# Second linear attention: scores one block later, comparisons two blocks later, one of each behind every residual addition

### What is the reference?

```python
# linear attention (third sublayer): output projection, then the residual
out = jnp.einsum('bhnd,bhde->bhne', Q, KV) * Z
x = x + (jnp.einsum('bnm,dm->bnd', out, Wo) + bo)

# the fourth sublayer works on the 256 tokens with the highest scores
h = _layernorm(x)
scores = jnp.einsum('btd,d->bt', h, w_router)
_, idx = jax.lax.top_k(scores, 256)
idx = jnp.sort(idx, axis=-1)
...                      # attention and MLP on h[idx]
output = h.at[b, idx].set(gated)
x = x + output
```

### Which lines change?

`on_scalar` stays (0, 4, 8, 0): four comparisons of block 1 and eight of block 2 are ScalarE's.

```diff
     def comparisons(n):
-        return ([("act" if u < on_scalar[n] else "dve", u, n * BW, (n + 1) * BW, False) for u in range(n * BT)] +
-                [("dve", u, u * P, (n + 1) * BW, True) for u in range(n * BT, (n + 1) * BT - 1)])
+        return ([("dve", u, u * P, (n + 1) * BW, True) for u in range(n * BT, (n + 1) * BT - 1)] +
+                [("act" if u < on_scalar[n] else "dve", u, n * BW, (n + 1) * BW, False) for u in range(n * BT)])
 # sync: store_bases(n) holds the loop that stood here
-                for i in range(BT):
-                    t = n * BT + i
-                    sp.wait_ge(s["base_out"], t + 1)
-                    sp.dma_start(io["out"][t * P:(t + 1) * P, :], base[:, t % 2, :]).then_inc(k.base_in[t % 2], 16)
+                if n < 2:
+                    store_bases(n)
+            store_bases(2)
+            store_bases(3)
 # gpsimd
             def bases(n):
+                pool.wait_ge(s["score_out"], min(n + 2, NB) * BT if n >= 2 else (n + 1) * BT)
                 for i in range(BT):
                     t = n * BT + i
-                    pool.wait_ge(s["norm_out"], t + 1)
...
                     pool.wait_ge(s["ln_stats"], n)
+                    if n >= 2:
+                        pool.wait_ge(s["norm_out"], (n - 1) * BT)
 # scalar (compare now takes its items as an argument)
             for n in range(NB):
+                if n == NB - 1:
+                    compare(1, numbered(1, "act")[0:2])
                 norm(n)
                 diagonals(n)
-                if n:
-                    compare(n - 1)
+            compare(1, numbered(1, "act")[2:])
+            compare(2, numbered(2, "act"))
 # tensor, behind the output tile i of block n
-                if n >= 1:
-                    spread(n - 1)
-                if n >= 2:
-                    for engine in ("dve", "act"):
-                        for comparison in numbered(n - 2, engine):
-                            count(engine, *comparison)
+                    if i == 0 and n >= 2:
+                        spread(n - 2)
+                    if i == 2 and n >= 3:
+                        for comparison in numbered(n - 3, "dve"):
+                            count("dve", *comparison)
+            spread(NB - 2)
+            for comparison in numbered(NB - 3, "dve") + numbered(NB - 2, "dve"):
+                count("dve", *comparison)
+            on_act = numbered(NB - 3, "act") + numbered(NB - 2, "act")
+            for comparison in on_act[0:2]:
+                count("act", *comparison)
             spread(NB - 1)
...
 # vector: score(t) is one tile now; within(n, i) is one comparison of block n with itself
 # (for i = 3 the ties and the tile's own comparison, which let ScalarE start on the bank)
+                    if n >= 2:
+                        score((n - 2) * BT + i)
+                    if n >= 3:
+                        within(n - 3, i)
-                if n:
+                if 1 <= n < NB:
                     shifts(n - 1)
-                    score(n - 1)
-                if n >= 2:
-                    compare(n - 2)
-            compare(NB - 1)
+            within(NB - 2, 0)
+            within(NB - 2, 1)
+            shifts(NB - 1)
+            within(NB - 2, 2)
+            within(NB - 2, 3)
+            for i in range(BT):
+                score((NB - 1) * BT + i)
+            for i in range(BT):
+                within(NB - 1, i)
+            for comparison in numbered(NB - 1, "dve")[BT - 1:]:
+                compare(NB - 1, *comparison)
```

More of the change, by code:

```diff
@@ L1573, in _, with store_bases @@
         def _(sp):
+            def store_bases(n):
+                for i in range(BT):
+                    t = n * BT + i
+                    sp.wait_ge(s["base_out"], t + 1)
+                    sp.dma_start(io["out"][t * P:(t + 1) * P, :], base[:, t % 2, :]).then_inc(k.base_in[t % 2], 16)
             sp.dma_start(eps_rows, io["eps_rows"]).then_inc(s["rows_in"], 16)
@@ L1640, in diagonals, with compare @@
                                    scale=rows[:, t, 2 * D:2 * D + 1]).then_inc(s["diagonal_out"], 1)
-            def compare(n):
-                for q, u, start, end, _ in numbered(n, "act"):
+            def compare(n, items):
+                for q, u, start, end, _ in items:
                     act.wait_ge(s["bank_read"], n + 1)
@@ L1725, in _ @@
                         inverses(n + 1, i + 1)
-                if n >= 1:
-                    spread(n - 1)
-                if n >= 2:
-                    for engine in ("dve", "act"):
-                        for comparison in numbered(n - 2, engine):
-                            count(engine, *comparison)
+                    if i == 0 and n >= 2:
[9 more added lines that the diff above has]
+                count("act", *comparison)
             spread(NB - 1)
-            for comparison in numbered(NB - 2, "dve"):
-                count("dve", *comparison)
-            on_act = numbered(NB - 2, "act")
             for j, comparison in enumerate(numbered(NB - 1, "dve")):
                 count("dve", *comparison)
-                if j % 2 and j // 2 < len(on_act):
-                    count("act", *on_act[j // 2])
-            for comparison in on_act[len(numbered(NB - 1, "dve")) // 2:]:
+                if j % 2:
+                    count("act", *on_act[2 + j // 2])
+            for comparison in on_act[2 + len(numbered(NB - 1, "dve")) // 2:]:
                 count("act", *comparison)
@@ L1788, in shifts, with score @@
                                          ALU.mult).then_inc(s["shift_out"], 1)
-            def score(n):
-                if n == 0:
+            def score(t):
+                if t == 0:
                     dve.wait_ge(s["router_in"], 16)
[L1793 to L1813, removed]
+                dve.wait_ge(s["norm_out"], t + 1)
@@ new lines, in score, with compare @@
+                if t:
+                    dve.wait_ge(s["score_out"], t)
+                dve.tensor_tensor_reduce(junk, rows[:, t, D:2 * D], router, 1.0, 0.0, ALU.mult, ALU.add,
+                                         rows[:, t, 2 * D:2 * D + 1]).then_inc(s["score_out"], 1)
+            def compare(n, q, u, start, end, own):
+                if q >= 8:
+                    dve.wait_ge(counted["dve"], q - 7)
+                    dve.wait_ge(compared_out["dve"], q - 7)
+                if own:
+                    ties(u)
+                part = 1 + n - u // BT
+                dve.tensor_scalar(compared["dve"][q % 8][:, 0:end - start], spread_scores[:, start:end],
+                                  rows[:, u, 2 * D:2 * D + 1], 0.0, ALU.is_gt, ALU.add,
+                                  accum_out=higher[:, u, part:part + 1]).then_inc(compared_out["dve"], 1)
@@ L1815, in compare, with within @@
+            def within(n, i):
+                if i == 0:
+                    dve.wait_ge(s["broadcast"], (n + 1) * BT)
+                if i < BT - 1:
+                    compare(n, *numbered(n, "dve")[i])
+                    return
                 u = (n + 1) * BT - 1
@@ L1841, in _ @@
                         quotient(n, i + 1)
-                if n:
-                    shifts(n - 1)
-                    score(n - 1)
-                if n >= 2:
-                    compare(n - 2)
-            compare(NB - 1)
+                    if n >= 2:
[3 more added lines that the diff above has]
+                if 1 <= n < NB:
+                    shifts(n - 1)
+            within(NB - 2, 0)
[5 more added lines that the diff above has]
+                score((NB - 1) * BT + i)
+            for i in range(BT):
+                within(NB - 1, i)
+            for comparison in numbered(NB - 1, "dve")[BT - 1:]:
+                compare(NB - 1, *comparison)
             dve.wait_ge(compared_out["dve"], all_of("dve"))
```

### What did one profiled run look like?

One profiled execution on the slowest core, in us unless ns is written; L12 is line 12 of the kernel. 1 busy time (PEld: TensorE's weight loads), 2 busy tenths in 40 slices (PEclk: granted clock), 3 DMA queues, 4 the chain that ended last, 5 costly groups with the idle time before them and its releaser, 6 DMA issues. The chain is left out here.

```text
span 1141.9 us, 10813 instructions
## 1 busy us (share of the span) xinstructions
PE 1039.8 (91%) x3920; PEld 608.9 (53%) x3920; DVE 469.5 (41%) x974; ACT 260.4 (23%) x551; POOL 187.4 (16%) x240
## 2 busy tenths in 40 slices
PE   7799899999999999999979999998877369898998
PEld 3444444644466677777534444444323258675775
DVE  5585755574122222211153333113566935772001
ACT  2225233520002121111202111111113422442000
POOL 2202111005500000000035634310023310000000
PEclk9899899999999999999999999998889579998999
DMA  9700000213556667676233202000384534222440
GB/s 356 289 1 0 1 1 0 92 67 131 191 183 205 213 223 227 204 215 205 83 106 106 74 8 67 0 1 28 62 270 111 148 112 141 89 93 74 148 148 18
DMA packets 52997, 133.93 MB, mean 117 GB/s; under 512 B 5280, under 2 KB 21920, under 8 KB 50256
## 3 DMA queue, kind: packets, MB, share of 16 engines
q1 hardware_dynamic: 42784, 106.43, 29.9%
q0 software_dynamic: 5664, 18.35, 4.8%
q10 hardware_dynamic: 4496, 8.46, 1.9%
HBM read 95.20 MB, written 38.29 MB: 117 GB/s over the span
## 5 line engine op out<-in xcount | busy, mean ns | idle before, releaser
L746 PE MATMUL ps<-arena 128*128 128x256 f32 x640 | 142.6, 382 | 2.4 <-PEq L186 2.4
L746 PEld LDWEIGHTS ps<-arena 128*128 128x128 f32 x640 | 122.5, 192 | 26.5 <-issue 10.1
L2117 PE MATMUL ps<-arena,xnt 128*128 128x256 f32 x448 | 102.2, 387 | 4.2 <-DVE arena L2264 2.8
L2117 PEld LDWEIGHTS ps<-arena,xnt 128*128 128x128 f32 x448 | 86.6, 195 | 19.7 <-issue 5.8
L1162 PE MATMUL ps<-arena 128*128 128x512 f32 (+1 forms) x192 | 86.5, 600 | 0.0
L1274 POOL DMA_INDIRECT arena<-expert_out,small x32 | 34.7, 1083 | 274.3 <-DMA expert_out<-arena 265.3
L1720 PE MATMUL ps<-arena 128*128 128x512 f32 x128 | 65.9, 671 | 15.1 <-DVE rows L1765 15.1
L1231 DVE TENSOR_TENSOR arena<-ps,arena 128x256 f32<-128x256 f32 x32 | 13.6, 425 | 141.2 <-ACT arena L1188 141.2
L746 PE MATMUL ps<-xnt,arena 128*128 128x512 f32 x160 | 69.7, 592 | 0.0
L463 PE MATMUL ps<-arena,xnt 128*128 128x512 f32 x128 | 58.3, 600 | 2.1 <-DVE arena L662 1.9
L455 PE MATMUL ps<-arena 128*128 128x512 f32 x128 | 57.3, 596 | 1.0 <-ACT arena L384 1.0
(11 more groups left out here) (317 smaller groups left out, 1408.6 us busy)
## 6 DMA issues: line engine op xcount, KB each, us to landing
xnt<-in_chunks_dram SPq DMA_DIRECT2D x48, 512.0 KB, 3.4
arena<-in_w_expert_dram SPq DMA_DIRECT2D x16, 1408.0 KB, 6.2
arena<-in_w_expert_dram SPq DMA_DIRECT2D x16, 768.0 KB, 5.2
rows_kept<-rows SPq DMA_DIRECT2D x4, 2052.0 KB, 12.0
expert_in<-arena SPq DMA_DIRECT2D x1, 8192.0 KB, 33.9
arena<-expert_in SPq DMA_DIRECT2D x64, 128.0 KB, 6.4
expert_out<-arena ACTq DMA_DIRECT2D x16, 512.0 KB, 6.5
out_dram<-arena SPq DMA_DIRECT2D x16, 256.0 KB, 2.0
```

Of the source, the lines that this page charges most:

```text
L746: mm = pe.matmul(out, w[:, j, lo:lo + P], x[:, j, :], start=(j == 0), stop=(j == KT - 1))
L2117: mm = pe.matmul(bank((what, i))[:, hh * SEL:(hh + 1) * SEL], chunk(what, i)[:, j, hh * P:(hh + 1) * P], ht[:, j, :], start=(j == 0), stop ...
```

### What were the times without the change?

| what | value |
|---|---|
| median of 3 runs | 1140.91 us (1139.11 to 1141.25) |
| the profiled execution | 1143.7 us, span 1141.9 us |
| granted TensorE clock, mean | 0.952 of full speed |
| PE busy | 1039.8 us (91%) |
| DVE busy | 469.5 us (41%) |
| ACT busy | 260.4 us (23%) |
| POOL busy | 187.4 us (16%) |

### Did it help?

| | median | runs |
|---|---|---|
| before | 1140.80 us | 1139.11 to 1141.25, 4 runs |
| changed | 1130.02 us | 1128.59 to 1131.54, 4 runs |

A forecast was written before the change was run, and what follows sets the result against it. VectorE's work per addition nearly matches TensorE's; GpSimd's store queue takes much back. Three blocks gain 18 us, 11 after GpSimd's delay, 7 to 8 at the gather: 1133.5 us, range 1125 to 1139.5.

The forecast's parts named there:

- a score and a comparison behind each addition: Residual additions: VectorE's work per addition nearly equals TensorE's 3.4 to 4.7 us a tile, so a block takes about 17 us.
- The wait of VectorE for the reciprocal of block 2: Ahead of shifts(2): GpSimd, in bases(0) until 857, gives the reciprocal at 858; VectorE stands still about 10 us.
- the stretch of additions: Block 0's last addition to block 3's: the last falls near 869, 862 without GpSimd's delay; 11 us gained.
- The tail: Last addition to gather: late base rows end near 907 beside the placement; gather near 910 instead of 917.3, 7 to 8 us gained.
- ScalarE's comparisons: Behind the last addition: two comparisons, the norms, then ten comparisons of 1.33 us, ending near 894.5 instead of 905.3.
- The way to slower: GpSimd's late bases delay reciprocals and gather by over 8 us more than counted; kernel 1144 us; chance of slower 0.05.

### Why was the prediction right?

The prediction forecast 1133.5 us in a range of 1125 to 1139.5; 1130.02 us was measured, against 1140.80 us before. The main cause of the gain is the interleaving: VectorE's scores and comparisons no longer stand as a block between two blocks of residual additions, so TensorE's waits ahead of its output products fell from 15.1 to 1.6 us, and the stretch from the last addition of block 0 to that of block 3 from 69.88 to 56.23 us. It is shown by itself by two kernels that both lack GpSimd's base rows (its additions for the unchosen tokens, and their stores): 1132.78 us with the old order and 1115.54 us with the new one, where the traces show 13.1 us of it in this stage and 3.7 us behind it, at a granted clock of 0.94 and 0.96. In the traces the base rows cost 13.4 us under the new order and 11.0 us under the old, which leaves 10.7 us; the medians differ by 10.8 us.

- That a score and a comparison behind each addition hide in TensorE's time was right. The price was off: 17 us were put on a block, 51 us for three. With the base rows left out three blocks took 48.24 us (16.24, 17.25 and 14.75 us), 16.1 us each, and TensorE was busy for all of it: its work set the pace.
- The wait of VectorE for the reciprocal of block 2 was right in cause and size: 10 us were forecast, 9.03 us were measured. The forecast let it cost 7 us of the stretch; it cost 8.0 us (56.23 against 48.24 us). The cause, a base row waiting for a store that stood behind eight chunk loads, is shown: with the chunk loads moved ahead the wait was 0.51 us and the stretch 7.7 us shorter, while the same move in the kernel before changed nothing that shows (ratio 1.0004, 0.9985 to 1.0022).
- Together the stretch of additions was forecast to gain 11 us (11.8 us by the forecast's own two times, 880.8 and 869) and gained 13.65 us. This term was mis-sized, and it holds most of the 3.5 us by which the kernel beat the forecast: three blocks at 16.1 us instead of 17 are 2.8 us.
- The tail, from the last addition to the gather of the chosen rows, was forecast to give back about 4 us, from late base rows beside the placement, in which VectorE writes sixteen one-hot rows to list the chosen tokens. It gave back 2.95 us (36.49 to 39.44 us). The one-hot rows took 8.40 us instead of 4.29; without the base rows of blocks 2 and 3 they took 4.29 us again and the kernel 1125.94 us. The prediction had ScalarE's comparisons end 25.5 us behind the last addition; they ended 24.4 us behind it. The base rows themselves did not hold the gather: VectorE's last step ended at 899.13 and the gather began 1.25 us later, as in the kernel before.
- The way to slower, more than 8 us of delay beyond those counted, did not occur. But it shows in part once the other wait is gone: with the chunk loads moved ahead alone, the base rows ended last, the gather began 11.3 us behind the chosen tokens, and of the 7.7 us gained in the stretch of additions the tail took back 5.4 us (the kernel took 1126.15 us, 3.9 us less than with the change alone).

The Trainium skill, "SBUF — State Buffer", section "SBUF: two separate sides", says that VectorE and GpSimd share a port pair that is locked for a whole instruction, so that a VectorE instruction with two inputs in SBUF is blocked while GpSimd reads it. The trace agrees: an operation of VectorE on 16 elements, with both inputs in SBUF, took 1.17 us while a base row was under way on GpSimd, and 0.17 us in the kernel before, with GpSimd idle.

### What carries over to other kernels?

When work is spread between the steps of a pipeline, look at each engine's own program order for what the pipeline now needs earlier: here a 1 us reciprocal stood behind additions that waited for a bulk queue. A small store that frees a buffer should not share a queue with megabytes that nobody waits for, and side work should end before the serial part of the stage, not beside it. No run here moved it ahead; the two that left the late base rows out got back 4.65 us of the tail, or 10.3 us with the chunk loads early. Leave the side work out in both orders: that shows what the reordering is worth, and what the side work takes from it.

### What did the runs show of the hardware?

- A base row on GpSimd slows only some of VectorE's work. Scores, with two inputs in SBUF, took 0.69 us alone and up to 1.81 us beside it, though one of them kept its 0.69 us; the one-hot rows, with one tensor input in SBUF, took 0.34 us alone and up to 1.40 us. The quotients and comparisons, which read a tensor from PSUM, kept 0.69 and 0.75 us beside it, and one of the statistics, which read one tensor in SBUF, kept 0.69 us too. So it is not one tensor input in SBUF alone that makes the one-hot rows suffer, and what does was not tried.
- The 256 KB stores behind 2 MB of kept rows came late: GpSimd's wait for one was 9.59 us in the kernel before, with one such 2 MB store shortly ahead, 12.53 us in the changed one, with two, and 17.55 us with the chunk loads moved ahead, with the same two. Why the last is 5 us longer than the one before it stays open; it also began 4.5 us earlier in the span.
- TensorE's granted clock was the mean 0.88 of full speed (2.4 GHz) over the stretch of additions with 15.1 us of waits ahead of its output products, and 0.98 with 1.6 us.
